# Cross-attention and mixture-of-experts layer on one core: where the values of two batches are computed, and in which order the last sums are made

**Trace summary.** The page is one execution under the profiler, slowest core; times in us unless marked ns, Lnnn a source line. Parts: engine busy times, 40 slices in busy tenths (PEclk is TensorE's granted clock), DMA queues, the critical chain, the costliest instruction groups (busy, mean ns, idle before and its releaser), DMA issues.

```text
span 624.2 us, 13544 instructions
## 1 busy us (share of the span) xinstructions
PE 593.4 (95%) x4000; PEld 527.8 (85%) x4000; DVE 483.5 (77%) x1172; ACT 312.5 (50%) x637; POOL 243.0 (39%) x354
## 2 busy tenths in 40 slices
PE   3999999999999999999999999999999999999994
PEld 2898998989899899898878888888888888888883
DVE  4786879797978888886587678888887888846665
ACT  3344657677675758576664443443333333323221
POOL 3459303535261707162728314444444444410000
PEclk9899999999999999999999999999999999999997
DMA  6301222525267524058659663333333333268984
GB/s 214 95 2 34 70 101 68 171 68 171 68 238 264 183 93 155 19 203 296 207 197 327 206 226 101 107 103 109 104 107 99 99 107 104 80 200 294 312 270 135
DMA packets 58794, 93.76 MB, mean 150 GB/s; under 512 B 5768, under 2 KB 48008, under 8 KB 56424
## 3 DMA queue, kind: packets, MB, share of 16 engines
q1 hardware_dynamic: 49584, 70.45, 34.8%
q0 software_dynamic: 7136, 19.96, 9.2%
q10 hardware_dynamic: 2008, 2.52, 1.2%
HBM read 54.09 MB, written 38.83 MB: 149 GB/s over the span
## 4 chain that ended last, share of the span: by engine, by line
PE 73%; DVE 11%; ACT 7%; issue 5%; DMA 2%; POOL 1%; SPq 0%; DVEq 0%; ACTq 0%; POOLq 0%
PE ps L1465 49%; PE ps L1545 9%; PE ps L1534 5%; ACT xn L772 3%; PE ps L1458 3%; PE ps L1752 2%; PE ps L1775 2%; DVE prob L1097 2%; PE ps L1588 2%; DVE attnT L1009 2%; DVE gf L1305 1%; ACT we_sb L833 1%; ACT probT L765 1%; DMA xs<-xs_scratch 1%; DMA maskr_i<-in_mask_rows 1%
## 5 line engine op out<-in xcount | busy, mean ns | idle before, releaser
L736 POOL DMA_INDIRECT ys_scratch<-ye,yidx x71 | 69.6, 980 | 109.8 <-DMA ys_scratch<-ye,yidx 82.8
L1465 PE MATMUL ps<-we_sb,xsT 128*128 x426 | 110.3, 394 | 0.7 <-issue 0.7
L1465 PE MATMUL ps<-x2t_sb,sw_sb 128*128 128x512 f32 (+1 forms) x384 | 93.2, 392 | 0.0
L1465 PEld LDWEIGHTS ps<-we_sb,xsT 128*128 128x128 f32 x426 | 75.2, 188 | 13.2 <-issue 0.9
L1465 PEld LDWEIGHTS ps<-x2t_sb,sw_sb 128*128 128x128 f32 x384 | 70.1, 188 | 13.3
L947 ACT ACTIVATE hT<-ps 128x256 fp32r<-128x256 f32 x71 | 27.3, 385 | 106.7 <-PE ps L1775 106.7
L674 POOL DMA_INDIRECT xs_scratch<-scaled,posi x64 | 67.0, 1047 | 26.3 <-issue 17.1
L1545 PE MATMUL ps<-vblk,probT 128*128 128x102 f32 x640 | 76.1, 274 | 0.0
L1545 PEld LDWEIGHTS ps<-vblk,probT 128*128 128x128 f32 x640 | 74.6, 192 | 0.7
L765 ACT ACTIVATE probT<-ps 128x512 f32<-128x512 f32 (+1 forms) x96 | 46.8, 522 | 46.6 <-PE ps L1534 46.3
L1383 DVE TENSOR_TENSOR hb<-ps,b_sb 128x512 f32<-128x512 f32 x71 | 49.1, 692 | 25.6 <-PE ps L1465 25.6
(11 more groups left out here) (168 smaller groups left out, 1025.2 us busy)
## 6 DMA issues: line engine op xcount, KB each, us to landing
xs<-xs_scratch SPq DMA_DIRECT2D x71, 130.0 KB, 2.1
x2t_scratch<-x2T SPq DMA_DIRECT2D x8, 1024.0 KB, 4.5
x2t_sb<-x2t_scratch SPq DMA_DIRECT2D x7, 1024.0 KB, 7.4
xa<-in_x SPq DMA_DIRECT2D x8, 512.0 KB, 6.0
xr<-in_x SPq DMA_DIRECT2D x8, 512.0 KB, 4.8
x_scratch<-x SPq DMA_DIRECT2D x8, 512.0 KB, 3.2
we_sb<-in_w SPq DMA_DIRECT2D x8, 512.0 KB, 5.9
y_a<-ys_scratch SPq DMA_DIRECT2D x8, 512.0 KB, 5.1
```

Of the source, the lines that this page charges most:

```text
L736: pool.indirect_dma_start(ys_d, bass.IndirectOffsetOnAxis(yidx[:, t % NY:t % NY + 1], 0), ye[:, j, :], None).then_inc(y_out[j].sem, 16)
L1465: ins = nc.tensor.matmul(o, lhsT(a), rhs(b), start=first and n == 0, stop=last and n == len(PASSES) - 1, **kw)
```

**Timings so far.**

| what | value |
|---|---|
| median of 3 runs | 629.08 us (627.17 to 630.64) |
| the profiled execution's own time | 626.02 us |
| its span in the profile | 624.2 us |
| TensorE busy | 593.4 us, 95% of the span |
| VectorE / ScalarE / GpSimd busy | 483.5 / 312.5 / 243.0 us |
| mean granted TensorE clock | 0.991 of full speed |

**Reference program.**

```python
x = x + attention(layernorm(x), ctx, ctx, mask, Wq, bq, Wk, bk, Wv, bv, Wo, bo)   # softmax over 77 keys
xt = layernorm(x).reshape(-1, 256)
scores = softmax(xt @ gate_w.T); top_vals, idx = top_k(scores, 2)
xs = xt[:, None, :] * weights[:, :, None]
for e in range(8):
    h  = silu(xs @ w1[e].T + b1[e])
    x2 = h @ w2[e].T + b2[e]
    x3 = xs @ w3[e].T + b3[e]
    y += sum((x2 * x3) masked to the tokens that chose e)
z = (silu(xt @ sw1.T) * (xt @ sw2.T)) @ sw3.T      # the shared expert, all tokens
return x + (y + z)
```

**Modification.** At the start, the value products of batches 2 and 3 stand right behind those of batches 0 and 1, ahead of the first group's transposes of xn, where they stood behind these transposes. In the last stage, the two expert rows and x1 are added first, into zx; when the shared result is there, each bank is added to its half of zx straight into r_b, and each half is stored by itself. The loads of the next expert rows and x1 start when zx is made. The loops of VectorE and SyncE over the four groups are unrolled, sum_b stands behind slice 2 in the first of the groups and behind slice 0 in the others, and sum_a behind slices 3, 2, 2 and 1. For the last group TensorE makes up 2 and up 3 ahead of down 1, 2 and 3.

```diff
@@ -334,8 +334,8 @@
                                "hT_lo", "y2_done", "yb_ok", "ye_ok", "yidx_ok"))
 
         ya_in, yb_in = event("ya_in", 48), event("yb_in", 32)
-        sa_ok, ra_ok, sb_ok, rb_ok = (event(n) for n in ("sa_ok", "ra_ok", "sb_ok", "rb_ok"))
-        ra_out, rb_out = event("ra_out", 16), event("rb_out", 16)
+        sa_ok, ra_ok, sb_ok = (event(n) for n in ("sa_ok", "ra_ok", "sb_ok"))
+        ra_out, rb_out, wb_ok = event("ra_out", 16), event("rb_out", 32), event("wb_ok")
 
         x_g = x.rearrange("(g t p) d -> g p t d", t=TT, p=P)
         x1_g = x1_d.rearrange("(g t p) d -> g p t d", t=TT, p=P)
@@ -550,28 +550,29 @@
                 for k in range(2):
                     sp.dma_start(y_b[:, k], rows(ys_g[k], g)).then_inc(yb_in.sem, 16)
 
-            def after(k, to_come):
-
+            def store_b(k):
+                for c in range(DC):
+                    zx_ok.wait(sp, k + NB, c)
+                    sp.dma_start(rows(out_g, k + NB)[:, 2 * c:2 * c + 2, :], r_b[:, 2 * c:2 * c + 2, :]
+                                 ).then_inc(rb_out.sem, 16)
+
+            load_b(NB)
+            load_a(0)
+            for k in range(NB):
+                if k:
+                    store_b(k - 1)
+                if k < NB - 1:
+                    wb_ok.wait(sp, k)
+                    load_b(k + NB + 1)
+                    load_x1(k + NB + 1)
                 ra_ok.wait(sp, k)
                 sp.dma_start(rows(out_g, k), r_a[:, :, :]).then_inc(ra_out.sem, 16)
-                if to_come:
+                if k < NB - 1:
                     load_a(k + 1)
-                    if to_come > 1:
-                        ab_done.wait(sp, k + NB)
-                        load_x2t(k + NB + 2)
-                    zx_ok.wait(sp, k + NB)
-                    load_x1(k + NB + 1)
-                rb_ok.wait(sp, k)
-                sp.dma_start(rows(out_g, k + NB), r_b[:, :, :]).then_inc(rb_out.sem, 16)
-                if to_come:
-                    load_b(k + NB + 1)
-
-            load_a(0)
-            load_b(NB)
-            with sp.Fori(0, NB - 2) as k:
-                after(k, 2)
-            after(NB - 2, 1)
-            after(NB - 1, 0)
+                if k < NB - 2:
+                    ab_done.wait(sp, k + NB)
+                    load_x2t(k + NB + 2)
+            store_b(NB - 1)
             ra_out.wait(sp, NB - 1)
             rb_out.wait(sp, NB - 1)
 
@@ -1419,35 +1420,34 @@
                 ra_out.wait(dve, k - 1)
                 nc.vector.tensor_tensor(r_a[:, :, :], s_a[:, :, :], xz_sb[:, :, :], ALU.add).then_inc(ra_ok.sem, 1)
 
-            def shared_sum_b(k):
-                shared_sum(k + NB, lambda: rb_ok.wait(dve, k - 1))
-
             def sum_b(k):
                 yb_in.wait(dve, k)
                 nc.vector.tensor_tensor(s_b[:, :, :], y_b[:, 0], y_b[:, 1], ALU.add).then_inc(sb_ok.sem, 1)
                 sb_ok.wait(dve, k)
-                zx_ok.wait(dve, k + NB)
+                x1_in.wait(dve, k + NB)
+                nc.vector.tensor_tensor(zx[:, :, :], s_b[:, :, :], x1_sb[:, :, :], ALU.add).then_inc(wb_ok.sem, 1)
+
+            def out_b(k):
+                wb_ok.wait(dve, k)
                 rb_out.wait(dve, k - 1)
-                nc.vector.tensor_tensor(r_b[:, :, :], s_b[:, :, :], zx[:, :, :], ALU.add).then_inc(rb_ok.sem, 1)
-
-            def after(k, first):
+                for c in range(DC):
+                    z_acc.wait(dve, k + NB, IC - 1 + c)
+                    nc.vector.tensor_tensor(r_b[:, 2 * c:2 * c + 2, :], zx[:, 2 * c:2 * c + 2, :],
+                                            ZB[c][:, :].rearrange("p (t d) -> p t d", d=D),
+                                            ALU.add).then_inc(zx_ok.sem, 1)
+
+            xz_out.wait(dve, NB - 1)
+            for k in range(NB):
                 for i in range(IC):
                     gated(k + NB, i)
-                    if i == 0 and not first:
-                        shared_sum_b(k - 1)
+                    if i == 0 and k:
+                        out_b(k - 1)
                     gated_low(k + NB, i)
-                    if i == 0 and not first:
-                        sum_b(k - 1)
-                    if i == 2:
+                    if i == (0 if k else 2):
+                        sum_b(k)
+                    if i == (3, 2, 2, 1)[k]:
                         sum_a(k)
-
-            xz_out.wait(dve, NB - 1)
-            after(0, True)
-            after(1, False)
-            with dve.Fori(2, NB) as k:
-                after(k, False)
-            shared_sum_b(NB - 1)
-            sum_b(NB - 1)
+            out_b(NB - 1)
 
 
         @block.tensor
@@ -1633,10 +1633,6 @@
                     elif att:
                         pe.wait_ge(s_vblk, B)
                     transpose4(xn, GB, xnT_done)
-                if s == -1:
-                    pe.wait_ge(s_kraw, DC)
-                    values_of(2)
-                    values_of(3)
                 if att:
                     probs_V(s, 2)
                     probs_T(s, 3, (0, 1))
@@ -1668,6 +1664,9 @@
             pe.wait_ge(s_wv, 16)
             values_of(0)
             values_of(1)
+            pe.wait_ge(s_kraw, DC)
+            values_of(2)
+            values_of(3)
             pe.wait_ge(s_cst, 16)
             pe.wait_ge(s_pool0, 7)
             steps(step)
@@ -1801,9 +1800,17 @@
             hb_ok.wait(pe, NT - 1)
             hT_lo.wait(pe, NT - 1)
             shared(NB, True)
-            with pe.Fori(NB + 1, NG) as g:
+            with pe.Fori(NB + 1, NG - 1) as g:
                 shared(g)
-            shared_down(NG - 1, IC - 1)
+            shared_up(NG - 1, 0)
+            shared_down(NG - 2, IC - 1)
+            shared_up(NG - 1, 1)
+            shared_down(NG - 1, 0)
+            shared_up(NG - 1, 2)
+            shared_up(NG - 1, 3)
+            shared_down(NG - 1, 1)
+            shared_down(NG - 1, 2)
+            shared_down(NG - 1, 3)
 
 
 _OUT = (B, S, D)
```

**Estimate beforehand.** TensorE, busy for 95% of the span, was taken to bound the kernel, so gains come only at its two ends: 1.2 + 1.8 + 2.3 + 0.2 = 5.5 us, 629.1 - 5.5 = 623.6 us, range 621.0 to 626.6 us.

**After the run.** New time over old: 0.993, so faster.

The changed kernel takes 624.39 us in the median of 7 runs (621.14 to 625.72), the kernel before 627.60 us in 7 runs (627.15 to 630.64). The ratio is 0.993, with a 95% interval from 0.9905 to 0.9955: 0.45% to 0.95% faster, 2.8 to 6.0 us. The profiled execution took 624.39 us, and its span is 622.6 us; the span before was 624.2 us.

What follows compares the result with a forecast made beforehand.

Steps and rivals of the forecast that it cites:

- The kernel is bound by TensorE, so only its pauses count: Whole kernel: TensorE is busy for 95% of the span, so the change pays only where it stands still, at the two ends.
- the wait of 1.84 us ahead of the last down product is covered by two down products: Last stage: with up 3 first, down 1 and down 2, about 1.6 us each, cover the wait; gain 1.8 us.
- After the last matmul only one half addition remains: Kernel's end: VectorE's 3.1 us shrink to a 0.69 us half addition and about 0.1 us of handing over; gain 2.3 us.
- The term for the smaller last store: Kernel's end: the last store carries half the bytes, an estimated 0.2 us less.
- The end in all: Last stage: the covered wait, shorter VectorE work and smaller store together, 1.8 + 2.3 + 0.2 us.
- At the start the query products no longer wait for the values of batches 2 and 3, and all that follows moves forward by 1.2 us: Start: those value products fit into TensorE's 3.21 us idle time before the transposes; gain about 1.2 us if VectorE and ScalarE follow.
- The middle of the last stage stays as it is: Last stage's middle: VectorE does as many passes, and its slack and the early loads hide their new places; no term.
- The feared hold-up of TensorE by VectorE's and SyncE's new order: Last stage: 2 us lost in each of four groups, ending at 632 us; chance of slower by over 0.5%: 0.04.

**Why the prediction was right in its total, and wrong in one of its steps.**

The prediction was 623.6 us, in a range from 621.0 to 626.6; measured were 624.39 us against 627.60 us for the kernel before, ratio 0.993 with a 95% interval from 0.9905 to 0.9955. **The main cause of the gain is the end of the kernel: the last stage, from its first up product to the end of the span, takes 71.90 us instead of 76.54.** Two traces of the unchanged end gave 76.54 and 76.21 us; with the new end put into the kernel alone, without the values' move, it was 71.88 us and the ratio 0.9918 [0.9883, 0.9953].

That the forecast time came within 0.8 us of the measured one is partly luck, as two errors cancel. The forecast started from 629.1 us, the median of three runs, where seven runs gave 627.60 us; and it took off 5.5 us, where the medians differ by 3.2 us and the ratio stands for 4.4 us (2.8 to 6.0 us). From 627.60 us the same sum would have given 622.1 us, still inside the range.

**The kernel is bound by TensorE, so only its pauses count: right.** From the first scores to the first expert tile all eight traces (of the kernel before, the changed kernel and its variants) agree within 0.9 us (334.06 to 334.92), so what the start gained or lost was still there 334 us later. Beyond that point the traces cannot tell, since the expert stage varied by 3.6 us between them.

**At the end, the wait of 1.84 us ahead of the last down product is covered by two down products: right, with 0.34 us left.** With TensorE's old order put back it was 1.45 us again, and the last stage 1.08 us longer. So most of this term is TensorE's order. The other 0.4 us came, by the rows, from moving the additions of the other half's results (r_a) out of the way of the last slice's gating, which the prediction did not name. Another small part was not in the sum either: behind the 1.84 us wait the clock was 0.50 from about 616.9 us and the last down product took 1.96 us, and behind the wait of 0.34 us it took 1.69 us at full clock. In two other traces with the old end it took 1.70 and 2.64 us, so what this part is worth varies between executions, from nothing to about 0.95 us.

**After the last matmul only one half addition remains: right.** VectorE's time behind it fell from 3.12 us (617.65 to 620.77) to 0.72 us (619.04 to 619.76), 2.4 us against 2.3 forecast. The term for the smaller last store was too small: from the last addition to the end of the span it is 2.84 us instead of 3.43, so 0.6 us instead of 0.2, a size for which no row stood behind the forecast. The Trainium skill, DMA: Bandwidth & Descriptors, "Anatomy of one DMA — SWDGE (gpsimd) path", says that most of the fixed cost of a transfer on that path is the wait for the receipt of the write. The store here is issued by SyncE, and its traces show only that most of its time does not go by its bytes: halving the last store's 512 KB left 2.84 of 3.43 us. No run here shows the receipt. The end in all was forecast at 4.3 us and gave 4.64.

**At the start the query products no longer wait for the values of batches 2 and 3, and all that follows moves forward by 1.2 us: wrong in its second half, as far as the traces show.** The queries did start 1.20 us sooner after the transposes (2.64 us instead of 3.84). But the prediction took the value products behind the transposes for work that is only in the way. They also filled a pause in which TensorE otherwise waits 1.57 us for ScalarE and VectorE to split xnT, and they took upon themselves the stretch at half clock that follows an earlier pause. With them gone, twelve query matmuls took 5.49 us instead of 3.43, at a granted clock of 0.50 until about 23.8 us, and the scores started 0.75 us later after the transposes than before. With that pause and the one ahead of the transposes filled by products that nobody reads, the clock was 1.00 throughout, the query matmuls took 3.06 us, and the scores started 8.01 us after the transposes instead of 10.32: in these traces the pauses are what cost the clock. Whether they cost it differs between executions: the mean granted clock over the span was 0.999 or 1.000 in all 18 executions with such filling products, and in 8 of 15 with the new end and the same start without them, where 6.9 us at half clock would have left at most 0.9945. So the loss of 0.75 us is that of one profiled execution. Of the two other traces with the moved values and no filling, one (TensorE's old order at the end) shows a loss of 0.62 us and one (the values moved alone) a gain of 0.33 us; none shows the gain of 1.2 us. The Trainium skill, TensorE: Matmul & The Clock Gate, "What's actually happening", says that a gate passes half or all of the clock's pulses according to how busy the engine has been recently; these traces agree, with 0.50 behind the pauses of 1.46 and 1.57 us and 1.00 where both were filled. The same page of the Trainium skill says that the number of matmuls at half clock differs between runs of one kernel; here the same start gave 5.49 us in two kernels and 4.61 us in a third for these twelve matmuls.

With the move alone the ratio was 1.0005 [0.9979, 1.0032], where 1.2 us stand for 0.998: the times show no gain and just do not exclude the forecast one. By the trace of the changed kernel the sum becomes 4.64 - 0.75 = 3.9 us instead of 5.5, beside the 3.2 us of the medians and the 4.4 us of the ratio.

**The middle of the last stage stays as it is: right.** Up to the end of the last matmul that stage takes 68.34 us instead of 69.99, and the 1.65 us between them are, to within some 0.1 us, the removed wait of 1.5 us and a last down product of 1.69 us instead of 1.96. The feared hold-up of TensorE by VectorE's and SyncE's new order (2 us a group) did not come.

**What stays open.** The two profiled executions differ by 1.6 us only, since the expert stage was 190.91 us in one and 188.72 in the other; the kernel before, profiled again, had 190.70, so this is scatter between executions. TensorE's waits for late loads make up 1.8 of the 2.19 us between these two, and 0.5 of the 1.98 us between the two executions of unchanged code; the rest is not explained. And filling the pauses at the start brought the scores 2.3 us forward in two traces but no gain in the times (ratios 0.9955 and 0.9948 to the kernel before, against 0.993 without), although the clock was at least 0.999 in all of these executions. Part of the answer is that 8 of 15 executions without the filling had no long stretch at half clock either; the scatter of the times hides the rest, or something further on takes it back, which no run here tells apart.

**What to carry to other kernels.**

The end of a kernel is worth taking apart by itself: whatever does not need the last product is added ahead of it, the last store is cut small, and the last products are ordered so that one is left to cover the gating of the last; each of these can be priced from a few rows of the timeline. Work that stands in front of a critical product may be what keeps TensorE's clock up: before it is moved away, ask whether a pause takes its place, and price the products behind that pause at the half clock too. The mean clock of every execution then tells how often that price is paid, which one trace cannot. A change of 0.5% is better judged by one stage's length in several traces (here 71.8 to 71.9 against 76.2 to 77.2 us) than by one pair of spans, between which unchanged code differed by 2 us.

**What the runs showed of the hardware that was not expected.**

Pauses of 1.46 and 1.57 us with 1.07 us of work between them stood around the start of a stretch of 6.9 us at a granted clock of 0.50, from about 17.0 to 23.8 us, though TensorE worked without a pause from 18.05 us on. A pause of 1.83 or 1.84 us near the end was followed by a clock of 0.50 in two traces of three. Adding 1.46 us or 2.9 us of useless matmuls made the first scores start sooner after the transposes, by 2.3 us (10.32 to 8.02 and 8.01 us). The length of one stage made of 71 expert tiles with identical instructions varied from 188.7 to 192.3 us over eight profiled executions.
